# A macaron block on eight cores: the first weights loaded as f32 and cast on chip, the first tile turned on TensorE

## The diff under test

The loads of `A1`, `Wt` and `A2` move to the SP queue as plain f32 loads, into the buffers that later hold x (`XR`) and the FFN results (`Tr`). ScalarE and VectorE cast them to bf16 there. P now runs one half of the columns at a time over all eight row groups, chunk by chunk as the casts come. The first x is loaded between the fourth and the fifth chunk of `A2`, and the second when all of `A2` is cast; `Wk` and `Wv` stay casting loads of GpSimd, issued behind the last of `A2` and the end of P. Layernorm 1 of seven blocks, not six, is turned on TensorE. For the first four blocks of layernorm 2 GpSimd does the normalisation (ScalarE did), TensorE the turn and ScalarE the copy out of PSUM (transposing DMAs did). `ffn1(6)` moves ahead of the first K chunk. The order of the blocks' work on VectorE, ScalarE and GpSimd is set anew for the first tiles, by the `lead_` functions.

```diff
 NB = 4 * NT
 TPS = S_LEN // TILE
 NCH = D // 128
-NPE = 6
+NPE = 7
 KLATE = 8 * NT - 8
 
 
...
 
+    A1F = [XR[c // 4][:, D * (c % 4): D * (c % 4) + D] for c in range(NCH)]
+    WT0F = [XR[2][:, 512 * c: 512 * c + 512] for c in range(NCH)]
+    WT1F = Tr
+    A2F = [XR[2 - c // 4][:, D * (c % 4): D * (c % 4) + D] for c in range(NCH)]
+
     sem = nc.alloc_semaphore
...
-
         def load_x(k):
             s.dma_start(out=XR[k % 3].rearrange("p (sb d) -> p sb d", d=D),
                         in_=x_d[k * TILE:(k + 1) * TILE, :].rearrange("(sb p) d -> p sb d", p=128),
                         ).then_inc(s_x[k % 3], 16)
 
         for c in range(NCH):
-            s.wait_ge(s_w1[2][c], 16)
-        load_x(0)
+            s.dma_start(out=A1F[c], in_=a1_d[128 * c: 128 * c + 128, :]).then_inc(s_a1[c], 16)
+            s.dma_start(out=WT0F[c], in_=wt_d[128 * c: 128 * c + 128, 0:512]).then_inc(s_wt0[c], 16)
+        for i in range(4):
+            s.dma_start(out=WT1F[i].rearrange("p (c d) -> p c d", d=512),
+                        in_=wt_d[256 * i: 256 * i + 256, 512:D].rearrange("(c p) d -> p c d", p=128),
+                        ).then_inc(s_wt1[i], 16)
+        for c in range(NCH):
+            if c < 4:
+                s.wait_ge(v_cast, 4 * c + 3)
+            else:
+                s.wait_ge(a_cast, c + 1)
+                s.wait_ge(v_cast, 2 * c + 2)
+            s.dma_start(out=A2F[c], in_=a2_d[128 * c: 128 * c + 128, :]).then_inc(s_a2[c], 16)
+            if c == 3:
+                s.wait_ge(a_cast, 4)
+                s.wait_ge(v_cast, 8)
+                load_x(0)
+        s.dma_start(out=ibf, in_=ibf_d).then_inc(s_ibf, 16)
+        for n in ("bq", "bk", "bv"):
+            s.dma_start(out=bcol[n], in_=bcol_d[n]).then_inc(s_bcol, 16)
+        s.wait_ge(a_cast, NCH + 4)
+        s.wait_ge(v_cast, 2 * NCH + 8)
+        load_x(1)
         s.dma_start(out=BF, in_=brow_d["bfn"].partition_broadcast(128)).then_inc(s_bf, 16)
-        for c in range(NCH):
-            s.wait_ge(s_a2[c], 16)
-        load_x(1)
         s.wait_ge(s_wv, 16)
         load_x(2)
...
@@ -239,15 +285,6 @@
             g.dma_start(out=dst.rearrange("p (c d) -> p c d", d=D),
                         in_=src.rearrange("(c p) d -> p c d", p=128)).then_inc(done, 16)
 
-        for c in range(NCH):
-            load_chunk(W2, a1_d, c, s_w1[0][c], 0, 512)
-            load_chunk(W1, wt_d, c, s_w1[0][c], 0, 512)
-        for c in range(NCH):
-            load_chunk(W2, a1_d, c, s_w1[1][c], 512, D)
-        for c in range(NCH):
-            load_chunk(W1, wt_d, c, s_w1[2][c], 512, D)
-        for c in range(NCH):
-            load_chunk(W3, a2_d, c, s_a2[c])
         g.wait_ge(v_const, 1)
 
...
+        def norm2_first(b):
+            if b < 2:
+                g.wait_ge(p_t1, b + 3)
+            else:
+                g.wait_ge(p_t2, b - 1)
+            g.wait_ge(g_r2, b + 1)
+            g.tensor_scalar(out=U[2 + b % 2], in0=XR[0][:, D * b: D * b + D], scalar1=rs[2][b][:, 2:3],
+                            scalar2=rs[2][b][:, 1:2], op0=ALU.add, op1=ALU.mult).then_inc(g_n2, 1)
+
+        rstd_ln1(0)
+        rstd_ln1(1)
         g.wait_ge(p_pt, 16)
-        g.wait_ge(s_x[1], 16)
+        g.wait_ge(s_a2[7], 16)
         load(W1, wk_d, s_wk)
         load(W2, wv_d, s_wv)
+        rstd_ln1(2)
+        rstd_ln1(3)
         rstd_ln1(4)
         rstd_ln1(5)
-        for b in range(4):
-            rstd_ln2(b)
         rstd_ln1(6)
+        rstd_ln1(7)
+        rstd_ln2(0)
+        norm2_first(0)
+        rstd_ln2(1)
+        norm2_first(1)
+        rstd_ln2(2)
+        norm2_first(2)
+        rstd_ln2(3)
+        norm2_first(3)
+        rstd_ln1(8)
         rstd_ln2(4)
-        rstd_ln1(7)
         rstd_ln2(5)
-        rstd_ln1(8)
-        g.wait_ge(p_m, 8)
...
-        def p_matmuls(mlo, h, loaded, count):
+        def p_matmuls(h):
             for c in range(NCH):
-                if loaded is not None:
-                    t.wait_ge(loaded[c], count)
-                for m in range(mlo, mlo + 4):
+                if h == 0:
+                    t.wait_ge(a_cast, c + 1)
+                    t.wait_ge(v_cast, 2 * c + 1)
+                elif c % 2 == 0:
+                    t.wait_ge(v_cast, 2 * NCH + 1 + c // 2)
+                for m in range(NCH):
+                    if h == 0 and m == 4:
+                        t.wait_ge(v_cast, 2 * c + 2)
                     if h == 1 and c == 0:
                         if m % 2 == 0:
                             t.wait_ge(a_pt, m // 2 + 1)
@@ -327,10 +387,8 @@
                     if c == NCH - 1:
                         ins.then_inc(p_pt, 1)
 
-        p_matmuls(0, 0, s_w1[0], 32)
-        p_matmuls(4, 0, s_w1[1], 16)
-        p_matmuls(0, 1, s_w1[2], 16)
-        p_matmuls(4, 1, None, 0)
+        p_matmuls(0)
+        p_matmuls(1)
 
...
-        def ffn1(b):
+        def ffn1(b, between=None):
             if b >= NPE + 2:
                 t.wait_ge(v_b1, b - 1)
             elif b == NPE + 1:
-                t.wait_ge(v_b1, NPE)
+                t.wait_ge(a_t1, NPE)
+                t.wait_ge(a_t2, 4)
             elif b == NPE:
-                t.wait_ge(a_t1, NPE)
+                t.wait_ge(v_b1, NPE - 1)
             elif b >= 3:
                 t.wait_ge(v_b1, b - 2)
             if b < NPE:
...
                                    lhsT=UF[b % 4][:, 128 * c: 128 * c + 128],
                                    rhs=Mb[:, D * c + 512 * h: D * c + 512 * h + 512],
                                    start=(c == 0), stop=(c == NCH - 1))
-            ins.then_inc(p_f1, 1)
+                if h == 1:
+                    ins.then_inc(p_f1, 1)
+                elif between is not None:
+                    u2_transpose(between)
 
...
+        def u2_transpose(q):
+            t.wait_ge(g_n2, q + 1)
+            if q < 2:
+                t.wait_ge(a_t1, NPE - 1 + q)
+            else:
+                t.wait_ge(a_t2, q - 1)
+            for c in range(NCH):
+                ins = t.transpose(out=psT[(NPE + q) % 2][:, 128 * c: 128 * c + 128],
+                                  in_=U[2 + q % 2][:, 128 * c: 128 * c + 128], identity=ibf)
+            ins.then_inc(p_t2, 1)
+
         m_rows(4)
+        u1_transpose(0)
         m_rows(5)
-        u1_transpose(0)
+        u1_transpose(1)
         m_rows(6)
-        u1_transpose(1)
         m_rows(7)
+        ffn1(0)
         u1_transpose(2)
-        ffn1(0)
+        ffn1(1)
         u1_transpose(3)
-        ffn1(1)
+        ffn1(2)
         u1_transpose(4)
-        ffn1(2)
+        ffn1(3)
         u1_transpose(5)
-        for b in range(3, NPE):
-            ffn1(b)
+        u1_transpose(6)
+        ffn1(4)
+        u2_transpose(0)
+        u2_transpose(1)
+        ffn1(5)
+        u2_transpose(2)
+        ffn1(6, between=3)
...
     def scalar_program(a):
-        for h in range(2):
-            for m in range(0, NCH, 2):
-                a.wait_ge(p_pt, 8 * h + m + 1)
-                a.activation(out=W4[:, D * m + 512 * h: D * m + 512 * h + 512], in_=HB[m],
-                             func=AF.Copy).then_inc(a_pt, 1)
+        for c in range(NCH):
+            a.wait_ge(s_a1[c], 16)
+            a.activation(out=W2[:, D * c: D * c + 512], in_=A1F[c][:, 0:512], func=AF.Copy).then_inc(a_cast, 1)
+
+        def p_out(m, h):
+            a.wait_ge(p_pt, 8 * h + m + 1)
+            a.activation(out=W4[:, D * m + 512 * h: D * m + 512 * h + 512], in_=HB[m], func=AF.Copy).then_inc(a_pt, 1)
+
+        def a2_cast(c):
+            a.wait_ge(s_a2[c], 16)
+            a.activation(out=W3[:, D * c: D * c + D], in_=A2F[c], func=AF.Copy).then_inc(a_cast, 1)
+
+        for m in range(0, NCH, 2):
+            p_out(m, 0)
+        a2_cast(0)
+        a2_cast(2)
+        for m in range(0, NCH, 2):
+            p_out(m, 1)
+        a2_cast(4)
+        a2_cast(6)
 
...
+        def u2_out(q):
+            a.wait_ge(p_t2, q + 1)
+            a.activation(out=U2F[0].rearrange("p (c t) -> p c t", t=TILE)[:, :, 128 * q: 128 * q + 128],
+                         in_=psT[(NPE + q) % 2].rearrange("p (c t) -> p c t", t=128), func=AF.Copy).then_inc(a_t2, 1)
 
...
+        u1_out(0)
         m_out(4)
         m_out(5)
-        u1_out(0)
         m_out(6)
         u1_out(1)
         m_out(7)
+        tanh1(0)
         u1_out(2)
+        tanh1(1)
         u1_out(3)
-        tanh1(0)
         u1_out(4)
-        tanh1(1)
+        tanh1(2)
         u1_out(5)
-        norm2(0)
-        u2_turn(0)
-        tanh1(2)
-        norm2(1)
-        u2_turn(1)
         tanh1(3)
-        norm2(2)
-        u2_turn(2)
-        norm2(3)
-        u2_turn(3)
+        u1_out(6)
+        u2_out(0)
+        u2_out(1)
+        u1_turn(7)
+        u2_out(2)
+        u2_out(3)
         tanh1(4)
-        u1_turn(6)
         tanh1(5)
-        u1_turn(7)
+        tanh1(6)
+        a.wait_ge(s_bcol, 48)
+        k_out(0, 0)
+        u1_turn(8)
+        k_out(0, 1)
         norm2(4)
         u2_turn(4)
...
```

(223 more changed lines are left out.)

1 line of the change is left out of this document (removed).

## The program it belongs to

```python
x = x + 0.5 * ffn(layernorm(x))          # ffn(u) = tanh(u @ W @ A1 @ A2 + bias)
x = x + attn(layernorm(x))
x = x + 0.5 * ffn(layernorm(x))          # the same weights again

# attn(u): linear attention with elementwise state, per sequence
Q, K = elu(u @ Wq + bq) + 1, elu(u @ Wk + bk) + 1
V = u @ Wv + bv
KV, Ksum = sum_s(K * V), sum_s(K)
out = gelu((Q * KV / (Q * Ksum + 1e-6)) @ Wo + bo)
```

## Where the time went without the edit

| | before |
|---|---|
| median of 3 executions | 1469.63 us (1466.16 to 1470.79) |
| profiled execution | 1468.52 us |
| its span, slowest core | 1467.0 us (cores from 1456.1) |
| PE busy | 1402.4 us, 96% |
| DVE busy | 1154.7 us, 79% |
| ACT busy | 815.2 us, 56% |
| POOL busy | 373.9 us, 25% |

### Its profile

How to read it: one execution, slowest core, us unless ns; L and a number is a source line. 1 busy time by engine, 2 the same in 40 slices (tenths; PEclk the granted TensorE clock), 3 DMA queues, 4 the chain that set the end, 5 groups by cost and what they waited for, 6 DMA issues and landing times.

```text
span 1467.0 us, 22446 instructions; the slowest of 8 cores (1456.1 to 1467.0 us)
## 1 busy us (share of the span) xinstructions
PE 1402.4 (96%) x6448; PEld 628.5 (43%) x6448; DVE 1154.7 (79%) x2016; ACT 815.2 (56%) x1144; POOL 373.9 (25%) x446
## 2 busy tenths in 40 slices
PE   6964999999999999999999899999999999999997
PEld 2431444444444444444444344444444444444443
DVE  0455888888888888898755688888888888888888
ACT  0233454544444454545465667676777676767773
POOL 5101122222122122222100333223333332233333
PEclk9986999999999999999999899999999999999999
DMA  9797667999977766673371424455444445454424
GB/s 131 185 211 171 194 185 167 188 212 211 173 194 197 192 190 144 168 194 108 94 244 32 142 64 159 151 165 172 147 132 132 149 160 151 165 173 155 131 88 151
DMA packets 234713, 233.78 MB, mean 159 GB/s; under 512 B 200288, under 2 KB 204384, under 8 KB 226528
## 3 DMA queue, kind: packets, MB, share of 16 engines
q1 hardware_dynamic: 28032, 168.88, 31.5%
q10 hardware_dynamic: 196416, 48.78, 21.4%
q0 software_dynamic: 10144, 14.68, 7.0%
HBM read 114.34 MB, written 83.89 MB: 135 GB/s over the span
## 4 chain that ended last, share of the span: by engine, by line
PE 86%; DMA 3%; DVE 2%; ACT 2%; issue 2%; POOL 1%; DVEq 1%; ACTq 1%; POOLq 0%
PE pp L353 41%; PE pp L376 15%; PE pp L522 14%; PE pp L499 13%; PE pp L336 2%; PE pp L324 2%; DMA uf<-u 1%; DMA u2f<-u 1%; DMA W<-A 1%; DVEq L888 1%; POOL W L236 1%; ACTq L661 0%; ACT rr L672 0%; ACT er L714 0%; DVE er L1006 0%
## 5 line engine op out<-in xcount | busy, mean ns | idle before, releaser
L353 PE MATMUL pp<-u2f,W 128*128 128x512 bf16 x3008 | 668.9, 380 | 23.3 <-DMA u2f<-u 22.5
L353 PEld LDWEIGHTS pp<-u2f,W 128*128 128x128 bf16 x3008 | 294.5, 98 | 379.7 <-issue 26.1
L376 PE MATMUL pp<-Mb,uf 128*128 128x512 bf16 x1024 | 234.0, 382 | 9.0 <-DMA uf<-u 9.0
L522 PE MATMUL pp<-Mb,uf 128*128 128x512 bf16 x1024 | 231.5, 382 | 11.5 <-DMA uf<-u 8.2
L499 PE MATMUL pp<-W 128*128 128x512 bf16 x960 | 209.8, 379 | 0.5 <-DVE W L1021 0.5
L522 PEld LDWEIGHTS pp<-Mb,uf 128*128 128x128 bf16 x1024 | 98.6, 98 | 140.9 <-issue 29.0
L648 ACT ACTIVATE nb<-rs 128x1 f32<-128x1 f32 x64 | 18.8, 294 | 249.3 <-issue 134.0
L376 PEld LDWEIGHTS pp<-Mb,uf 128*128 128x128 bf16 x1024 | 100.6, 98 | 131.4 <-issue 13.4
L296 POOL TENSOR_SCALAR rs<-mv 128x1 f32<-128x1 f32 x64 | 30.6, 478 | 464.0 <-DVE mv L889 462.0
L258 POOL TENSOR_TENSOR rs<-rs,c_mhalf 128x1 f32<-128x1 f32 x64 | 66.0, 1030 | 305.4 <-DVE rs L903 305.4
L733 ACT ACTIVATE tr<-tr 128x1024 f32<-128x1024 f32 x64 | 67.8, 1059 | 135.2 <-DVE tr L1027 128.5
(11 more groups left out here) (63 smaller groups left out, 1531.4 us busy)
## 6 DMA issues: line engine op xcount, KB each, us to landing
xr<-x SPq DMA_DIRECT2D x16, 2048.0 KB, 11.2
y1sp<-xr SPq DMA_DIRECT2D x16, 2048.0 KB, 7.8
xr<-y1sp SPq DMA_DIRECT2D x16, 2048.0 KB, 8.2
out<-xr SPq DMA_DIRECT2D x63, 512.0 KB, 2.8
u2sp<-u2f SPq DMA_DIRECT2D x16, 1024.0 KB, 5.1
u2f<-u2sp SPq DMA_DIRECT2D x15, 1024.0 KB, 11.0
W<-A POOLq DMA_DIRECT2D x16, 128.0 KB, 12.1
W<-Wt POOLq DMA_DIRECT2D x16, 128.0 KB, 14.1
```

What stands on the lines that cost most here:

```text
L353: ins = t.matmul(out=bank, lhsT=w[:, D * d + 128 * c: D * d + 128 * c + 128], rhs=fm[:, TILE * d: TILE * d + TILE], start=(d == 0), stop=( ...
L376: ins = t.matmul(out=F1PAIR(b)[:, 512 * h: 512 * h + 512], lhsT=UF[b % 4][:, 128 * c: 128 * c + 128], rhs=Mb[:, D * c + 512 * h: D * c + 5 ...
L522: ins = t.matmul(out=fpair(k, q)[:, 512 * h: 512 * h + 512], lhsT=UF[b % 4][:, 128 * c: 128 * c + 128], rhs=Mb[:, D * c + 512 * h: D * c + ...
```

## On the chip

Faster: a run takes 0.6% less time than it did.

| | before | after |
|---|---|---|
| median of 12 executions each | 1470.4 us (1466.16 to 1473.41) | 1461.7 us (from 1456.1) |
| ratio after/before, 95% interval | | 0.994 [0.9916, 0.9963] |
| profiled execution | 1468.52 us | 1469.13 us |
| its span by core | 1456.1 to 1467.0 | 1441.0 to 1467.6 |
| mean of its eight cores | 1460.4 us | 1450.7 us |

The kernel got faster by 0.4 to 0.8%, about 9 us, where 34 were forecast. The ends of the cores now lie further apart: the mean fell by 9.7 us, and the profiled execution shows a core that gained nothing.

The account below looks back on a forecast made before the run. TensorE was taken to set the time over most of the span, but not in the opening. Some 40 us won there, less 7 us for slower loads and small waits, would reach the end: 1436 us, range 1424 to 1452.

Parts of the forecast that it names:

- The first tile's turning DMAs set the hole, and TensorE turns the rows in half a microsecond a block.: Opening: TensorE waits 22.55 us before the first K chunk, 9.01 before the seventh FFN block; turns there cost about 0.5 us.
- 6 MB of A1 and half of Wt arrive in 17 to 23 us, so block 0 of the FFN starts 11 us earlier.: Opening loads: P's first half ends near 22 us, P near 36, M near 64; ffn1(0) about 11 us before 75.28.
- VectorE paces from block 0 on, so that the first K chunk starts some 30 us after it.: From ffn1(0): VectorE needs some 4.4 us a block; fourth layernorm 2 ready near 91 us, first K chunk near 94.
- 7 us off for slower loads and small waits of the next tile's turning DMAs.: Deduction from the gain: 7 us for loads below 402 GB/s on eight cores and small waits for the next tile.
- The slowest core stands for all.: Opening waits of 22.55 and 9.01 us and the 140.6 us end of the seventh block served as the baseline.
- some 41 us: After seven FFN blocks and one chunk each of K and V: 98 to 100 us instead of 140.6, some 40 sooner.

Follow-up runs that it names:

- the repeated kernel: The changed kernel run again unaltered, on another chip, as yardstick: 1460.55 us, ratio to the kernel before 0.993; cores 4 to 7 at 1451.3 us.

## Review

### Why the prediction was wrong: half of the gain never came, and half of the rest was given back

The forecast was 1436 us (1424 to 1452); the kernel takes 1461.7, ratio 0.994 [0.9916, 0.9963]. The direction was right and the size was not: about 9 us instead of 34.

**Main cause of the outcome.** Turning the first tile on TensorE took away the wait of some 18 to 23 us that every core had ahead of its first K chunk, and brought FFN block 7 forward by 22 us on the mean of the cores (140.3 to 118.5). But the new order issues the turn of each block of layernorm 1 only one step ahead of its FFN matmuls, where the kernel before had two. (A step is one FFN block with the K and V matmuls behind it, 10.4 us.) A turning DMA that is issued behind an x load lands just after that load: 8 us and more, 10.4 on the median, instead of 3.1. One step is too short for that, and TensorE waits 3.1 to 5.6 us at block 10 on all eight cores and 1.6 to 3.5 us at block 14 on six, often with matmuls at half clock after it (on core 4 the granted clock was 0.50 from 154 to 160 us). By block 16 only 10 us of the 22 were left. With the lead alone put back to two steps, cores 4 to 7 took 1438.2 us in place of 1449.8 to 1451.3, and blocks 7 to 16 took 94.5 us instead of 105.0. With two of the x loads cut to a sliver instead, the wait behind one of them went and the one behind the next full load stayed: 1441.5 us. The other half of the shortfall is the opening, where the f32 loads won nothing: FFN block 0 started at 76.8 us, where 64 was forecast and the kernel before had 74.7.

Point by point:

- *The first tile's turning DMAs set the hole, and TensorE turns the rows in half a microsecond a block.* Right: the eight transpositions of a block took 0.61 us, and from FFN block 0 to the first K chunk TensorE no longer waits for a DMA, only 0.95 us for rows that GpSimd normalises. (The Trainium skill, page "VectorE: DVE Perf Modes", section "The three transpose paths", has TensorE well ahead of the DMA for a 128x128 turn; the trace agrees, 0.61 us against 3.1 us for eight of them, alone; the copy out of PSUM is ScalarE's and comes on top.) One reading was off: a turn of 16.85 us in the kernel before was put down to the casting loads of Wk and Wv, but these had landed at 97.5 us, before it was issued at 98.1; it ran beside an x load and a 2 MB store of the residual and landed at 114.9, 0.5 us after the store.
- *6 MB of A1 and half of Wt arrive in 17 to 23 us, so block 0 of the FFN starts 11 us earlier.* Wrong, and the first of the two failed terms. 17 to 23 us stand for 270 to 370 GB/s, marked down from a stretch of 4 us in which one x load had 402. Over the opening a core got 207 to 274 GB/s from 2 to 14 us and some 300 later; these 6 MB took 25 us and P's first half ended at 29 us, not 22 (core 5), small waits behind it added the rest, and block 0 started at 76.8 us (mean of the cores) against 74.7 before. With 2 MB less of A1 to read, and all casts kept, it started 7 us earlier and the time fell by about 8 us: the loads were the limit. With the old opening put back the time was the same, 1450.0 us on cores 4 to 7. So the f32 opening brought nothing; the measured gain is the turn on TensorE with its new order of blocks, which no run takes apart. (The Trainium skill, page "DMA: Bandwidth & Descriptors", section "Bandwidth", says that cores which stream from one HBM domain share it, about 358 GB/s each, and that faster figures are of one core alone; the opening agrees in kind, with less still, about 300. No run here loads on fewer cores, so that the other cores' loads lower the rate is argued and not shown.)
- *VectorE paces from block 0 on, so that the first K chunk starts some 30 us after it.* The distance was right, 75.5 to 104.8 us, and the reason was not, so that this term came out by luck: in these 29.3 us TensorE was busy for 28.4, with seven FFN blocks and nine turns back to back, and VectorE for 23.5. TensorE set the pace. The chunk came 11 us later than forecast because all of it started 11 us later.
- *7 us off for slower loads and small waits of the next tile's turning DMAs.* Too small, and the second failed term. The start alone cost 11 to 12, and blocks 7 to 16 gave back 12 more. The forecast did not ask which bulk move stands in front of each turn under the shorter lead. The trace of the kernel before held the answer: its 9.01 us wait was this same collision, an x load issued at 120.4 us and landed at 132.3, and the turn of block 6 issued at 121.3 and landed at 133.9.
- *The slowest core stands for all.* The sum took the stalls of the slowest core, 22.55 and 9.01 us. On the mean of the cores the two waits of the kernel before were 26.1 us, and its block 7 started at 140.3 us, not at the slowest core's 147.3, so there was less to win.

Put together: of some 41 us that the forecast counted before its deduction of 7, about 12 went with the late start and 7 with reading the slowest core, which leaves the 22 of block 7; 12 more went between blocks 7 and 16, which leaves 10.

**What stays open.** In one execution one core waited 27.7 us in place of 3 to 9. There two second turns took 29 and 33 us and a first turn 25, while the core moved 101 GB/s from 140 to 160 us with its DMA engines busy throughout (share 1.27). In the repeated kernel's profile no core did so. Nothing here says what slowed that core. Nor is it settled where all of the gain went when both failed terms were mended at once: 1436.9 us on cores 4 to 7, where the sum of the two would give about 1431, with single executions from 1432.8 to 1443.7. New waits behind block 16, up to 10 us on one core, were 2 us on the mean of the cores.

### What to carry to other kernels

When work is moved forward, look at each DMA in the new order for the bulk transfer that runs in front of it, and give it a lead of that transfer's time, not of its own. Before the opening loads are made "faster", divide the bytes by the rate that a core gets while all of them load; a burst of one load does not tell it. A gain at the head of a pipeline should be read again some steps later, with the same block in both kernels: here 22 us stood at block 7 and 10 at block 16.

### What was not expected of the hardware

A turning DMA of 128x1024 bf16 took 3.1 us alone. Behind an x load of 2 MB it lands just after the load: on core 1 the load ran from 138.6 to 149.0, the turn from 140.6 to 149.6. In the changed kernel's trace, from 120 to 720 us on all eight cores, 90 turns were issued less than 4 us behind an x load that was still in flight; they took 8.1 to 21.5 us, 10.4 on the median, and landed 0.6 to 3.0 us after it (in the repeated kernel 90 turns, 8.2 to 15.7 us, the same median). A turn behaved as if queued behind the load, although another engine's queue had issued it.

All eight cores reading weights at once got 207 to 350 GB/s each from 2 to 50 us, with the DMA share at 0.9 to 1.1, and some 400 to 415 for a few microseconds when an x load had little beside it on its core. A hint that neighbours share the rate: from 57 to 60 us cores 1, 3 and 5 had 407, 415 and 400 GB/s while cores 0, 2 and 4, whose x was issued 1.5 to 2 us later, moved 96, 90 and 74; from 60 to 63 us all six had 274 to 354. (Each core's time is counted from its own start, so this is a hint and no more.)
